# Sorting tokens by expert: slots inverted on chip and rows gathered, in place of rows scattered and read back

### What does this kernel compute?

```python
def _moe_forward(hidden_states, gate_w, w1, w3, w2, sw1, sw3, sw2):
    x = hidden_states.reshape(-1, H)
    T = x.shape[0]
    logits = x @ gate_w.T
    scores = jax.nn.softmax(logits, axis=-1)
    topk_w, topk_idx = jax.lax.top_k(scores, K)
    topk_w = topk_w / jnp.sum(topk_w, axis=-1, keepdims=True)
    h = jnp.einsum('th,ehi->eti', x, w1)
    g = jnp.einsum('th,ehi->eti', x, w3)
    y_all = jnp.einsum('eti,eih->eth', jax.nn.silu(h) * g, w2)
    tok = jnp.arange(T)[:, None]
    y_sel = y_all[topk_idx, tok]
    y = jnp.sum(y_sel * topk_w[..., None], axis=1)
    shared = jax.nn.silu(x @ sw1) * (x @ sw3) @ sw2
    return (y + shared).reshape(hidden_states.shape)

x = x + jnp.tanh(g_ffn[0]) * _L0_ffn_ref(_layernorm(x, axis=-1), ...)
```

### Which lines change?

The sorted tensor in DRAM, its filling with zeros and the scatter into it are gone. For each of the two choices VectorE splits the place of every token copy into a tile number (`high`) and a row (`low`) and writes one-hot tables of both; 32 matmuls multiply them, so that each of the 39 x 128 places receives the number of the copy that goes there, plus one, or zero where there is none. From that come the token to fetch (`token`) and the place of the result (`dest`). GpSimd gathers the rows of the normalized tokens straight into 28 buffers on chip, 4 in flight, ahead of the tile loop, and the other 11 within it. The weights of the choices are applied when the results are added to the stream, by two operations of VectorE for each tile; GpSimd's addition is gone. The index tables are made once at the start, and the weights of the next sublayer are loaded when the tile loop starts. The sorting functions are moved into `make_sorter`; its other operations on masks and ranks are those of before.

```diff
-        def clear_sync(sp, g):
...
-            sp.dma_start(rows[:, :, 0:D], clear_row[:, :].unsqueeze(1).to_broadcast([P, g.NT, D])).then_inc(cleared, 16)
-            sp.dma_start(rows[:, :, D:ROW], clear_place[:, 0:g.NT, :]).then_inc(cleared, 16)
...
+                link(dve.scalar_tensor_tensor(low, high, -float(P), value, ALU.mult, ALU.add))
...
+            def vector_hot(dve, k):
...
+                dve.tensor_tensor(rows[k], counting[:, :].unsqueeze(1).to_broadcast([P, TILES, P]),
+                                  low[:, k, :].unsqueeze(2).to_broadcast([P, TILES, P]), ALU.is_equal).then_inc(p.hot, 1)
+                n = [P, TILES, NT]
+                dve.tensor_tensor(columns[k][:, :, 0, :], counting[:, 0:NT].unsqueeze(1).to_broadcast(n), high[:, k, :].unsqueeze(2).to_broadcast(n),
+                                  ALU.is_equal).then_inc(p.hot, 1)
+                dve.wait_ge(p.hot, 4 * k + 2)
+                dve.tensor_tensor(columns[k][:, :, 1, :], columns[k][:, :, 0, :],
+                                  counting[:, k * TILES:(k + 1) * TILES].unsqueeze(2).to_broadcast(n), ALU.mult).then_inc(p.hot, 1)
+                dve.wait_ge(p.hot, 4 * k + 3)
+                dve.tensor_scalar(columns[k][:, :, 0, :], columns[k][:, :, 0, :], row1[:, :], None, ALU.mult).then_inc(p.hot, 1)
...
+            def vector_slots(dve):
+                link = links[0]
+                dve.wait_ge(p.inverse, 1)
+                link(dve.tensor_scalar(slot, inverse[:, 1, :], float(P), None, ALU.mult))
+                link(dve.tensor_tensor(slot, slot, inverse[:, 0, :], ALU.add))
+                link(dve.scalar_tensor_tensor(pad, slot, 0.0, pad_place, ALU.is_equal, ALU.mult))
+                dve.scalar_tensor_tensor(o.dest, slot, -1.0, pad, ALU.add, ALU.add).then_inc(p.slots, 1)
+                dve.wait_ge(p.slots, 1)
+                link(dve.tensor_scalar(slot, slot, -1.0, 0.0, ALU.add, ALU.max))
...
+                    link(dve.tensor_scalar(pad, slot, float(k * TOK), float(TOK), ALU.is_ge, ALU.mult))
+                    if k > 1:
+                        link(dve.tensor_tensor(slot, slot, pad, ALU.subtract))
+                dve.tensor_tensor(o.token, slot, pad, ALU.subtract).then_inc(p.slots, 1)
+
+            def vector_which(dve):
...
+            def tensor_inverse(pe):
+                hold(pe, p.hot, 4 * K)
+                for k in range(K):
+                    for t in range(TILES):
+                        mm = pe.matmul(inverse, rows[k][:, t, :], columns[k][:, t, :, :], start=k + t == 0, stop=k == K - 1 and t == TILES - 1)
+                mm.then_inc(p.inverse, 1)
...
+        def vector_combine(dve, K, share, y_back, s):
+            for x in range(TILES + K):
+                for k in range(K):
+                    t = x - k
+                    if 0 <= t < TILES:
+                        if k:
+                            dve.wait_ge(s.acc[k - 1], t + 1)
+                        else:
+                            dve.wait_ge(s.back[t % OUT_RING], 16 * (t // OUT_RING + 1))
+                        dve.scalar_tensor_tensor(X[:, t, :], y_back[:, t % OUT_RING, k, :], share[:, k, t:t + 1], X[:, t, :],
+                                                 ALU.mult, ALU.add).then_inc(s.acc[k], 1)
+                if x >= K:
+                    dve.wait_ge(s.acc[K - 1], x - K + 1)
+                    next_stat(dve, x - K)
+
...
-                for t in range(TILES):
-                    if t >= LINES:
-                        sp.wait_ge(sent[t % LINES], sent_up_to(t - LINES))
-                    rows = g.tokens[t * P:(t + 1) * P, :].unsqueeze(1).to_broadcast([P, K, D])
-                    sp.dma_start(lines[t % LINES][:, :, 0:D], rows).then_inc(p.rows[t % LINES], 16)
-                for t in range(TILES - LINES, TILES):
-                    sp.wait_ge(sent[t % LINES], sent_up_to(t))
-                for j in range(NT):
-                    if j >= AHEAD_IN:
-                        sp.wait_ge(s.here[j % AHEAD_IN], 16 * (j // AHEAD_IN))
-                    if j >= IN_RING:
-                        sp.wait_ge(s.lo, j - IN_RING + 1)
-                        sp.wait_ge(s.out, j - IN_RING + 1)
-                    sp.dma_start(got[:, j % IN_RING, :], g.sorted[j * P:(j + 1) * P, :]).then_inc(s.here[j % AHEAD_IN], 16)
+                sp.wait_ge(s.lo, 1)
...
-                pool.iota(row_int, [[TOK, K], [P, TILES]], base=0, channel_multiplier=1).then_inc(p.ones, 1)
-                pool.iota(at_int, [[P, NT]], base=0, channel_multiplier=0).then_inc(p.ones, 1)
-                pool.iota(rank_int, [[-1, E]], base=E, channel_multiplier=0).then_inc(p.ones, 1)
-                pool.memset(maskb[:, TILES, :], 0.0).then_inc(p.ones, 1)
-                pool.wait_ge(p.ones, 4)
-                pool.tensor_copy(pay[:, :, :, 0].rearrange("p t k -> p k t"), row_int).then_inc(p.ones, 1)
-                pool.tensor_copy(at_tile, at_int).then_inc(p.ones, 1)
-                pool.tensor_copy(by_rank, rank_int).then_inc(p.ones, 1)
                 pool.wait_ge(p.hi0, 1)
...
-                pool.wait_ge(p.paid, 1)
-                pool.wait_ge(p.where, 1)
-                pool.wait_ge(cleared, at["cleared"])
-
-                def payload(t):
-                    if t >= LINES:
-                        pool.wait_ge(sent[t % LINES], sent_up_to(t - LINES))
-                    pool.tensor_copy(lines[t % LINES][:, :, D:ROW], pay[:, t, :, :]).then_inc(p.lined, 1)
-                payload(0)
-                for t in range(TILES):
-                    if t + 1 < TILES:
-                        payload(t + 1)
-                    pool.wait_ge(p.lined, t + 1)
-                    pool.wait_ge(p.rows[t % LINES], 16 * (t // LINES + 1))
-                    for k in range(K):
-                        pool.indirect_dma_start(g.sorted, bass.IndirectOffsetOnAxis(ap=index[:, k, t:t + 1], axis=0),
-                                                lines[t % LINES][:, k, :], None).then_inc(sent[t % LINES], 16)
+                pool.wait_ge(p.slots, 2)
+                for i in range(2):
+                    pool.wait_ge(p.kept[i], 16 * 2)
+
+                def gather(j):
+                    if j >= FLIGHT:
+                        pool.wait_ge(sent[j % FLIGHT], moved_up_to(j - FLIGHT))
+                    if j >= IN_RING:
+                        pool.wait_ge(s.in_ps, j - IN_RING + 1)
+                    pool.indirect_dma_start(got[j % IN_RING], None, tokens,
+                                            bass.IndirectOffsetOnAxis(ap=sorter.token[:, j:j + 1], axis=0)).then_inc(sent[j % FLIGHT], 16)
+                for j in range(IN_RING):
+                    gather(j)
                 for j in range(NT):
-                    pool.wait_ge(s.lo, j + 1)
+                    pool.wait_ge(s.out, j + 1)
                     if j == 0:
                         pool.sem_clear(late.range)
-                    pool.wait_ge(s.out, j + 1)
-                    pool.indirect_dma_start(g.outputs, bass.IndirectOffsetOnAxis(ap=dest[:, j:j + 1], axis=0),
-                                            y_out[:, j % OUT_RING, :], None).then_inc(gone[j % OUT_RING], 16)
-                for t in range(TILES):
-                    pool.wait_ge(s.back[t % OUT_RING], 16 * (t // OUT_RING + 1))
-                    for k in range(1, K):
-                        if k > 1:
-                            pool.wait_ge(s.pair, t * (K - 1) + k - 1)
-                        pool.tensor_tensor(y_back[:, t % OUT_RING, 0, :], y_back[:, t % OUT_RING, 0, :], y_back[:, t % OUT_RING, k, :],
-                                           ALU.add).then_inc(s.pair, 1)
+                    pool.indirect_dma_start(outputs, bass.IndirectOffsetOnAxis(ap=sorter.dest[:, j:j + 1], axis=0),
+                                            y_out[:, j % OUT_RING, :], None).then_inc(gone[j % FLIGHT], 16)
+                    if j % EVERY == 0 and IN_RING + j // EVERY < NT:
+                        gather(IN_RING + j // EVERY)
...
-                        act.activation(y_out[:, i % OUT_RING, :], bank[6 + i % 2][:, 0:D], ACT.Copy,
-                                       scale=got[:, i % IN_RING, D + 1:D + 2]).then_inc(s.out, 1)
+                            act.wait_ge(gone[i % FLIGHT], moved_up_to(i - OUT_RING))
...
-                dve.tensor_copy(dest[:, j:j + 1], got[:, j % IN_RING, D:D + 1])
...
+                sorter.vector_tables(dve)
                 for i in range(BLOCKS):
                     vector_shift(dve, i)
-                router.vector_weights(dve)
+                    if i == 0:
+                        router.vector_weights(dve)
...
+                        if step == "hot0":
...
+                            dve.wait_ge(p.lo, E * LOW_PARTS)
+                            for i in range(2):
+                                dve.wait_ge(p.kept[i], 16 * 2)
...
-                        tensor_ranks(pe)
+                        sorter.tensor_ranks(pe)
+                    if u == at["inverse_at"]:
```

(144 more changed lines are left out.)

223 lines of the change are left out of this document (140 added, 83 removed).

### Where does the old version spend its time?

How to read it: one execution, slowest core, us unless ns; L and a number is a source line. 1 busy time by engine, 2 the same in 40 slices (tenths; PEclk the granted TensorE clock), 3 DMA queues, 4 the chain that set the end, 5 groups by cost and what they waited for, 6 DMA issues and landing times.

```text
span 1557.3 us, 25023 instructions
## 1 busy us (share of the span) xinstructions
PE 1254.8 (81%) x7195; PEld 937.7 (60%) x7195; DVE 955.3 (61%) x2322; ACT 718.0 (46%) x1364; POOL 449.3 (29%) x479
## 2 busy tenths in 40 slices
PE   4575699299965788888887999999789999997466
PEld 3354599277752454544555766666578888885344
DVE  7752455434476899999982445544474544556886
ACT  3551166133333788888872344433333333323275
POOL 3278034500011555556643122110200000103400
PEclk9778799699986999999995899997699999999589
DMA  7745134400102111110000000000000000210001
GB/s 222 124 124 176 38 110 150 140 20 17 45 0 82 42 42 41 40 38 4 28 8 15 7 8 7 7 0 21 21 21 21 21 20 20 81 54 14 1 14 41
DMA packets 72500, 73.36 MB, mean 47 GB/s; under 512 B 10603, under 2 KB 67710, under 8 KB 72414
## 3 DMA queue, kind: packets, MB, share of 16 engines
q1 hardware_dynamic: 69006, 62.98, 14.3%
q0 software_dynamic: 3408, 9.34, 1.7%
HBM read 53.62 MB, written 18.68 MB: 46 GB/s over the span
## 4 chain that ended last, share of the span: by engine, by line
PE 41%; DVE 14%; issue 7%; ACT 6%; POOL 2%; DVEq 0%; ACTq 0%; POOLq 0%
PE bank L935 11%; PE bank L956 5%; PE bank L2505 4%; PE bank L2544 3%; PE bank L2534 2%; PE bank L2068 2%; DVE work L2041 2%; PE bank L2491 2%; PE bank L2082 1%; DVE work L2031 1%; PE bank L2075 1%; PE bank L2560 1%; DVE resid L2058 1%; PE bank L2484 1%; PE bank L2941 1%
## 5 line engine op out<-in xcount | busy, mean ns | idle before, releaser
L2037 POOL TENSOR_TENSOR work<-work 128x512 f32<-128x512 f32 x128 | 163.0, 1274 | 169.8 <-DVE work L2031 169.8
L2068 PE MATMUL bank<-work 128*128 128x512 bf16 x512 | 135.7, 390 | 4.2 <-DVE work L2031 2.8
L2082 PE MATMUL bank<-work 128*128 128x256 bf16 x512 | 78.3, 275 | 38.1 <-ACT work L2025 24.4
L935 PE MATMUL bank<-xhi,whi 128*128 128x512 f32 x256 | 102.2, 399 | 6.0 <-PE bank L956 3.4
L2082 PEld LDWEIGHTS bank<-work 128*128 128x128 bf16 x512 | 41.5, 97 | 100.3 <-issue 96.6
L935 PE MATMUL bank<-xlo,whi 128*128 128x512 f32 x256 | 101.2, 395 | 0.0
L935 PE MATMUL bank<-xhi,wlo 128*128 128x512 f32 x256 | 100.9, 394 | 0.0
L2031 DVE TENSOR_TENSOR work<-work,bank 128x512 f32<-128x512 f32 x128 | 86.5, 676 | 19.7 <-ACT work L2014 15.6
L2020 ACT ACTIVATE work<-work 128x512 f32<-128x512 f32 x128 | 91.7, 716 | 6.0 <-DVE work L2051 5.7
L822 POOL TENSOR_TENSOR wlo<-raw,whi 128x1536 fp32r<-128x1536 f32 x8 | 28.1, 3511 | 223.9 <-ACT whi L836 223.9
L876 DVE TENSOR_TENSOR work<-work,bank 128x512 f32<-128x512 f32 x64 | 44.0, 687 | 78.3 <-PE bank L935 77.4
(11 more groups left out here) (448 smaller groups left out, 3427.3 us busy)
## 6 DMA issues: line engine op xcount, KB each, us to landing
f_got<-f_sorted SPq DMA_DIRECT2D x39, 129.0 KB
f_sorted<-clear_row SPq DMA_DIRECT2D x1, 4992.0 KB, 24.6
raw<-in_L_ffn_w SPq DMA_DIRECT2D x24, 176.0 KB
f_back<-f_outputs SPq DMA_DIRECT2D x16, 256.0 KB, 3.1
ctx_in<-in_ctx SPq DMA_DIRECT2D x32, 128.0 KB, 2.0
raw<-in_L_ffn_W SPq DMA_DIRECT2D x14, 256.0 KB, 3.3
f_lines<-f_tokens SPq DMA_DIRECT2D x12, 256.0 KB
resid<-in_x SPq DMA_DIRECT2D x4, 512.0 KB, 7.4
```

Source lines behind the costliest of these rows:

```text
L935: mm = pe.matmul(bank[2 * mat + u % 2][0:m, :], up_w(w, slot, mat, c, q), x[:, c, cols], start=j == 0, stop=j == 3 * DC - 1)
L2037: pool.tensor_tensor(prod[:, t % RING, :], once[:, t % 2, :], relu[:, t % RELUS, :], ALU.mult).then_inc(s.prod, 1)
L2068: mm = pe.matmul(bank[2 * m + t % 2][:, :], xqT[:, c, t * P:(t + 1) * P], up_w[:, slot, m, c, :], start=c == 0, stop=c == DC - 1)
L2082: mm = pe.matmul(bank[6 + t % 2][:, 0:D], wholeT[:, t % 2, c * P:(c + 1) * P], down_w[:, slot, c, :], start=c == 0, stop=c == IC - 1)
```

### What were the times without the change?

| what | value |
|---|---|
| median of three runs | 1554.21 us |
| the profiled execution | 1559.56 us, span 1557.3 us |
| TensorE busy | 1254.8 us (81%) |
| VectorE busy | 955.3 us (61%) |
| ScalarE busy | 718.0 us (46%) |
| GpSimd busy | 449.3 us (29%) |
| first feed-forward sublayer | 62 to 303 us of the span |
| its shared units | 99.6 to 188.7 us |
| its loop of 39 tiles | about 190 to 280 us |

### What did the forecast say?

The prediction took a stall in the shared network, read as instruction loads behind scatter traffic, as the removable loss, with TensorE filling the tile loop. Terms -28 + 9 - 1.5, about -20 us, gave 1534 us, range 1519 to 1549.

### What happened to the run time?

The kernel now needs 0.84% more time.

The changed kernel takes 1566.37 us, the median of 12 runs (1560.34 to 1585.07), where the kernel before took 1554.72 us in its 12. The ratio is 1.0084 with a 95% interval of 1.005 to 1.0119: slower by 0.8%, about 13 us. The forecast was 1534 us.

A forecast was written before the change was run, and what follows sets the result against it.

The forecast's parts named there:

- 26 us stall in the shared expert: First feed-forward sublayer, 137 to 163 us: TensorE and VectorE nearly idle beside the 32 scatters; forecast to vanish, minus 26 us.
- the half clock behind it: After the shared network's stall: a stretch at half clock, forecast to go with the stall, minus 2 us.
- with less traffic I expect no stall: Shared network: scatters, feeding copies and reading back of sorted rows go, so the stall ends; minus 26 us.
- instruction loads were stuck behind the traffic: Shared network, 137 to 163 us: reading of the waits called remote as instruction loads delayed by scatters and their copies.
- The comparison with the tile loop of before: Tile loop, 198 to 278 us: moves 132 GB/s without such a stall, against 176 GB/s in the stall.
- its old pace: Tile loop: gathers begin near 141 us and stay ahead of the loop, which takes 2.1 us a tile.
- its loads pace it: Combine: a GpSimd sum becomes a second VectorE operation, but the loads set the pace; about zero.
- the work added before the loop: Before the tile loop: one-hot writes for two choices and thirty-two inverting matmuls, together plus 9 us.
- the inverting matmuls: Before the tile loop: thirty-two matmuls, no dearer than 0.12 us each, add 3.5 us.
- The stage ahead: Before the choice of experts: GpSimd's index set-up leaves its queue, minus 1.5 us.
- the pace that I gave them: 28 gathers of 128 KB, four in flight: about 1.3 us each, the pace of the scatters.
- a way to a kernel that is not faster: Gathers hold up the same instruction loads, the 28 us stay, the added 9 are paid: 1562 us; slower given 0.06.

### Why was the prediction wrong?

**The main cause.** The forecast took a 26 us stall in the shared expert away, with 2 us more for the half clock behind it, because the scatters and copies that ran beside it went and the traffic fell. The stall stayed: from 148 to 175 us TensorE worked 5.1 us, and VectorE waited 23.5 us for something called remote, after 28.5 before. The step that failed is "with less traffic I expect no stall", and with it the reading under it, that instruction loads were stuck behind the traffic.

It is not the traffic. With the same bytes read by plain transfers of SyncE at 214 GB/s there was no stall and the kernel took 1536.5 us; with real gathers held to two in flight, one every 1.6 us (81 GB/s), there was none either, the shared expert ended at 162.1 us in place of 187.6, and the kernel took 1548.0 us in one run beside 1555.0 for one run of the kernel before. The stall is there where GpSimd issues indirect transfers one after the other, with 0.2 to 0.3 us between them: the scatters of before came every 1.3 us, the 28 gathers every 1.25.

Nor are instructions what the engines wait for. What comes late is TensorE's signals that its matmuls are done. In the changed kernel the matmuls started at 148.17 and 149.73 us were signalled at 160.88 and 174.91, and VectorE started at 161.00 and 174.93. Of TensorE's 36 signals in the shared expert, 28 came 0.3 to 0.4 us after the start of their matmul and eight, in the stretch of the gathers, up to 25 us after it. With plain reads all came within 0.43 us.

The comparison with the tile loop of before, which ran at 132 GB/s without a stall, misled me: what set it apart was that its scatters came 2.1 us apart, with GpSimd pausing 1.1 us in each tile, not its 132 GB/s against the 176 of the stall.

**Second, the tile loop.** I let it run at its old pace, since the gathers stayed ahead of it. They did, but 11 were issued within the loop, between scatters and with 0.3 us between them, and TensorE's signals came late again: in 5 of the 39 tiles ScalarE's copy of the result waited 1.2 to 1.7 us for one, and other copies waited less. The loop took 87.7 us in place of 79.5. With these 11 reads made plain it took 79.6. This is 8.2 us of the loss, and the reason why the kernel is slower and not merely no faster.

**Third, the combine.** I said that its loads pace it and booked zero; it took 1.7 us more. VectorE now spends 2 x 0.48 us on each tile beside the statistics of the norm and hardly waits between tiles, where before a GpSimd addition and the loads set the pace.

**Fourth, the work added before the loop.** I charged 9 us: 5 for each choice on VectorE, partly hidden, and 3.5 for the inverting matmuls. VectorE took 4.3 a choice and the matmuls 1.4 us in all. VectorE reached the sixth unit of the shared expert 33.7 us after the choice of experts began, against 28.9 before: nearly 5 us for the one-hot writes. The term was right in kind and too large: 9 us booked, 5 to 6 measured. It used up the 5 us by which the stall had shrunk.

**What held.** The stage ahead got 2.1 us shorter (1.5 forecast). The gathers kept the pace that I gave them (1.25 us), though they began at 135.0 us and not near 141. With all reads plain, which takes away the stall and the loop's delay, the sublayer ended 22.9 us earlier than before the change (281.2 against 304.1), where the forecast saved 20: the rest of the sum was close, and the stall carried it. That this kernel's 1536.5 us lie so near the forecast 1534 is partly luck, as the kernel before took 1565.4 us on that chip and not 1554. The forecast had named a way to a kernel that is not faster, gathers that hold up the same instructions, at 1562 us. The same stall did come with the gathers, though it was not instructions that they held up, and the figure was 4 us low, since it left out the loop.

**What stays open.** The trace models the ends of matmuls, so it does not tell whether the products themselves or only their signals were late; TensorE went on to start matmuls 0.12 us apart from 148.41 to 149.73 us while three signals were outstanding. Whether GpSimd's missing pause or a third gather in flight does the harm is open too, since holding the gathers to two changed both. And the plain reads changed the engine that issues as well as the kind of transfer, so no run tells whether plain transfers from GpSimd would do the same.

Of instruction loads the trace shows little. The profile counts instruction packets on two queues of their own: 40 packets of 16.5 KB on one (0.66 MB) and 44 of 8.2 KB on the other (0.36 MB). The Trainium skill, "Runtime: NRT & Kernel Launch", section "Instruction fetch mechanics", says that instructions are refilled in blocks of 16 KiB over a DMA queue of the sequencer, at a cost that is mostly hidden. The packets of the first queue agree in size. The only one between 132 and 175 us was moved at 148.5 us, and the run with plain reads has one there too, at 148.0, without a wait: nothing here speaks against "hidden". The Trainium skill, "DMA: Bandwidth & Descriptors", section "Queues, rings and completion order", says that a DMA engine takes turns between its queues, packet by packet. The run with plain reads, no wait beside 214 GB/s, agrees with that; the late signals are TensorE's and no run shows them on a DMA queue, so they do not bear on it.

### What carries over to other kernels?

A run of indirect transfers from GpSimd can cost the other engines more than its own time: look in the trace at what they wait for while GpSimd issues one after the other, and put a wait for an earlier transfer between them, which here brought the shared expert's end forward by 25 us and took a change of one condition. A wait whose releaser the profile does not name says nothing of its cause: look up which signals the instruction waits for, and when each was raised, before reading it as something else. When a stall coincides with traffic, look for a stretch with the same traffic of another kind before crediting its removal to fewer bytes. And reads moved onto an engine's queue share that queue with what it already issues in the loop.

### What did the runs show of the hardware?

- 28 gathers of 128 rows of 1 KB, issued every 1.25 us, stopped ScalarE and VectorE for 21 and 23.5 us; issued every 1.6 us with two in flight (28 of them), and every 3.0 us with one (12), they stopped neither. So small a difference in pace was not expected.
- What these engines waited for was TensorE's signals: raised 0.29 to 0.43 us after the start of the matmul elsewhere, up to 25 us after it beside gathers every 1.25 us. ScalarE's and VectorE's signals at 155.87 and 161.70 us came 0.01 us after the end of their instruction.
- 28 plain loads of the same size, at up to 214 GB/s, stopped nobody.
- Landing of one gather, seen where the next waits for it: 2.0 us after the end of its issue of 0.94 us.
- A matmul of 78 columns in 16 bits started every 0.04 us (32 in 1.35 us), where I had allowed 0.12.
- One-hot comparisons over 2,048 columns with 16-bit results took 2.28 us, 1.11 ns a column.
